# Home loads of the last group but one, issued chunk by chunk between the weight loads of the last group's first tiles

## What was changed

`results` takes a list of chunks. For group (1, 0) it is no longer called once with all four; SyncE calls it with chunk 0 ahead of the loads of tile 4's weights, with chunk 1 ahead of tile 5's, with chunk 2 ahead of tile 6's and with chunk 3 ahead of tile 7's. Loads, bytes and semaphores are the same; only their order in SyncE's list is another.

```diff
-            def results(l, g):
-
-                for u in range(Y_BUFS):
-                    sp.wait_ge(tile_sent[u], 16 * buffer_before(l, g + 1, u))
+            def results(l, g, of=range(GT // HOME_TILES)):
+
+                if 0 in of:
+                    for u in range(Y_BUFS):
+                        sp.wait_ge(tile_sent[u], 16 * buffer_before(l, g + 1, u))
                 last = min(GROUPS * l + g + 1, 2 * GROUPS - 1)
-                for c in range(GT // HOME_TILES):
+                for c in of:
                     at_least(sp, combined[c], 2 * (GROUPS * l + g))
...
-            results(1, 0)
             for s in range(-1, EXPERT_TILES):
+                if 1 <= s <= GT // HOME_TILES:
+                    results(1, 0, [s - 1])
                 step(1, 1, s)
                 if s == LOOP_FROM + X_BUFS:
                     stored(0)
```

## The computation

```python
# h: the tokens after layer 1's attention, 4096 x 128
weights, selected = phi_routing(h @ gate_w.T)          # two experts per token
for e in range(8):
    hid = silu(h @ w1[e].T) * (h @ w3[e].T)            # 128 -> 512
    out = out + wte[:, e:e + 1] * (hid @ w2[e].T)      # 512 -> 128
x = x + out
```

## Baseline

| | before |
|---|---|
| median of 3 runs | 964.6 us (955.02 to 966.97) |
| profiled execution | 965.51 us, span 963.7 us |
| PE busy | 790.0 us (82%) |
| VectorE busy | 595.9 us (62%) |
| DMA, mean over the span | 119 GB/s |
| mean granted TensorE clock | 0.933 |

### Its profile

How to read it: one execution, slowest core, us unless ns; L and a number is a source line. 1 busy time by engine, 2 the same in 40 slices (tenths; PEclk the granted TensorE clock), 3 DMA queues, 4 the chain that set the end, 5 groups by cost and what they waited for, 6 DMA issues and landing times.

```text
span 963.7 us, 17670 instructions
## 1 busy us (share of the span) xinstructions
PE 790.0 (82%) x5680; PEld 694.5 (72%) x5681; DVE 595.9 (62%) x1637; ACT 299.0 (31%) x725; POOL 411.7 (43%) x407
## 2 busy tenths in 40 slices
PE   5999977998998789678778676398898798699990
PEld 2676745775888789576778675378888788699990
DVE  5456658754654866476855758868468667554343
ACT  2324431232443233134333331333234333121211
POOL 2111120104426463366535662445337556366652
PEclk9999989999999899899999997598999999799996
DMA  8000012002326354742224454313246565788754
GB/s 288 1 1 1 1 44 61 12 19 62 104 64 184 104 163 104 239 120 66 75 67 124 124 139 142 84 55 113 83 123 185 172 192 164 247 237 247 227 167 136
DMA packets 89821, 114.20 MB, mean 119 GB/s; under 512 B 10896, under 2 KB 64016, under 8 KB 89360
## 3 DMA queue, kind: packets, MB, share of 16 engines
q1 hardware_dynamic: 79760, 92.75, 32.0%
q0 software_dynamic: 9984, 20.47, 7.9%
HBM read 96.66 MB, written 16.52 MB: 117 GB/s over the span
## 4 chain that ended last, share of the span: by engine, by line
PE 55%; DVE 23%; DMA 7%; ACT 5%; issue 5%; POOL 4%; SPq 1%; DVEq 0%; POOLq 0%; ACTq 0%
PE PS L792 16%; PE PS L784 7%; PE PS L883 5%; PE PS L907 5%; PE PS L896 3%; PE PS L854 3%; PE PS L920 3%; DVE act_g L1448 3%; DMA home<-tile_y,home_at 2%; DMA tile_x<-rows,token_at 2%; DVE stats L1463 2%; PE PS L955 2%; DMA normedT<-home 2%; DVE X L1777 2%; POOL rstd L664 1%
## 5 line engine op out<-in xcount | busy, mean ns | idle before, releaser
L792 PE MATMUL PS<-tile_xT,weights_mem 128*128 128x128 f32 x2184 | 299.8, 285 | 43.1 <-DVE act_g L1448 33.2
L792 PEld LDWEIGHTS PS<-tile_xT,weights_mem 128*128 128x128 f32 x2184 | 280.0, 200 | 53.9 <-issue 45.4
L653 POOL DMA_INDIRECT home<-tile_y,home_at x156 | 160.9, 1031 | 253.8 <-ACT tile_y L1193 194.0
L633 POOL DMA_INDIRECT tile_x<-rows,token_at x156 | 157.5, 1009 | 126.0 <-DVE home_at L1622 58.5
L784 PE MATMUL PS<-expert_mem,hidT 128*128 x1092 | 154.4, 283 | 3.4 <-DVE hidT L1451 1.9
L784 PEld LDWEIGHTS PS<-expert_mem,hidT 128*128 128x128 f32 x1092 | 139.4, 198 | 5.7 <-issue 5.3
L1448 DVE SCALAR_TENSOR_TENSOR act_g<-act_g,PS 128x384 f32<-128x384 f32 (+1 forms) x117 | 69.5, 594 | 83.9 <-ACT act_g L1206 83.4
L1206 ACT ACTIVATE act_g<-PS 128x384 f32<-128x384 f32 (+1 forms) x117 | 61.4, 525 | 142.4 <-PE PS L792 141.8
L1451 DVE SCALAR_TENSOR_TENSOR hidT<-act_g,PS 128x384 f32<-128x384 f32 (+1 forms) x117 | 70.0, 598 | 10.8 <-PE PS L792 6.9
L1193 ACT ACTIVATE tile_y<-PS 128x128 f32<-128x128 f32 x117 | 32.5, 278 | 118.5 <-PE PS L784 118.5
L883 PE MATMUL PS<-attention_mem 128*128 128x512 f32 x128 | 64.5, 631 | 4.8 <-ACT attention_mem L1193 4.8
(11 more groups left out here) (240 smaller groups left out, 1100.1 us busy)
## 6 DMA issues: line engine op xcount, KB each, us to landing
weights_mem<-in_wg SPq DMA_DIRECT2D x78, 256.0 KB
weights_mem<-in_wu SPq DMA_DIRECT2D x78, 256.0 KB
weights_mem<-in_wg SPq DMA_DIRECT2D x78, 176.0 KB
weights_mem<-in_wu SPq DMA_DIRECT2D x78, 176.0 KB
rows<-routed SPq DMA_DIRECT2D x4, 1024.0 KB, 6.0
normedT<-home SPq DMA_DIRECT2D x16, 256.0 KB, 4.5
routed<-home SPq DMA_DIRECT2D x16, 256.0 KB, 5.4
tile_x<-rows,token_at POOLq DMA_INDIRECT x156
```

The lines of the kernel that those rows point to most:

```text
L633: pool.indirect_dma_start(tile_x[:, t % X_BUFS, :], None, rows[l][g], bass.IndirectOffsetOnAxis(ap=token_at[:, n % 2, t:t + 1], axis=0)).t ...
L653: pool.indirect_dma_start(home[l][g], bass.IndirectOffsetOnAxis(ap=home_at[:, n % 2, t:t + 1], axis=0), tile_y[:, t % Y_BUFS, :], None).th ...
L792: mm = nc.tensor.matmul(bank(tile_banks(alone, c % 2)[m], j * P, (j + 1) * P), weights_mem[:, c % W_BUFS, m, j * P:(j + 1) * P], tile_xT[: ...
```

## On the chip

New time over old: 0.9933, so faster.

| | before | after |
|---|---|---|
| median | 962.64 us (20 runs, 955.02 to 968.97) | 956.47 us (20 runs, 950.83 to 965.27) |
| ratio, 95% interval | | 0.9933 [0.9913, 0.9953] |
| span of the profiled execution | 963.7 us | 955.7 us |
| mean granted TensorE clock | 0.933 | 0.939 |

The medians differ by 6.2 us, 0.7%: faster, and within 2%.

The account below looks back on a forecast made before the run. Where the change acts, TensorE was taken to wait for weights behind SyncE's home loads. 6 us of wait plus 2 us of clock, less 1 us of VectorE waits, gave 7 us: 957.6 us, range 953 to 963.

Parts of the forecast that it names:

- The wait for tile 4's weights: Last group, TensorE before tile 4: weights land near 830, about 6 us earlier, leaving 1 to 2 us idle of 7.24.
- The rival of a slower kernel: Shared queue: tile 4's weights still land near 834, each chunk holds VectorE and TensorE 2 us or more; 967 us.
- The clock: TensorE from tile 4: clock falls less, giving back up to 1.8 us on products, some on down product; 2 us summed.
- the waits for VectorE: Tiles 4 to 7: chunks 1 to 3 hold in-order VectorE and the next tile's transposed copy, costing 1 us.
- tiles 4 to 7 at 3.4 us each: Last group on TensorE: 3.4 us per tile rather than the later 2.8, tile 8 near 843.5 instead of 850.72.
- chunks 2 and 3: Home loads of group (1, 0): these chunks land at about 834 and 837 us, after chunk 1 at about 831.
- The rate of 285 GB/s: DMA queue when full: 2 MB home, 2 MB weights, gathers and scatters take some 15 us from 822.4.
- The reason given for the clock: TensorE before tile 4: an idle of 1 to 2 us is too short for the clock to fall as far.
- The lead: From tile 8 on, PE is full at 224 GB/s of DMA, so the time gained holds to the end.

## Review

### Why the prediction was right

The main cause of the gain: before, SyncE issued all eight home loads of group (1, 0), which bring its experts' results back, 2 MB in four chunks of two loads, ahead of tile 4's weights, so these were issued 7 us later than they could be and TensorE stood idle for 7.24 us. With two of the eight ahead, the second weight load is issued at 824.16 us instead of 831.02, and tile 4 starts 3.24 us after tile 3 instead of 10.19. The measured gain is 6.2 us (956.47 against 962.64); the forecast was 7 us (957.6 against 964.6), with a range of 953 to 963. The mechanism was right; that the sum came so close is in part luck, since two of its parts missed by about 1 us each, in opposite directions.

- The wait for tile 4's weights was forecast to shrink by 6 us, to 1 or 2 us. TensorE's idle ahead of tile 4 was only 0.29 us, and that step is 6.95 us shorter, 1 us more than forecast. The rest of this account hangs on it, and two runs bear it out. With three quarters of each home load's bytes left out and the order unchanged, the stretch from the start of tile 3's products to the start of tile 8's fell from 24.81 to 18.46 us, much as the reorder made it 18.20. With the other three chunks all placed ahead of tile 5's weights, tile 5 waited 4.15 us, and the kernel took 960.82 us, a ratio of 0.9992 [0.9964, 1.0019] to the kernel before.
- The rival of a slower kernel, weights of tile 4 still landing near 834 since the queue is shared, did not come: tile 4's products had started by 829.26.
- The clock was forecast to give back 2 us, and the waits for VectorE to take 1 us, with tiles 4 to 7 at 3.4 us each: together 1 us to the good. They came to 0.35 us to the bad, and this is the part of the sum that was mis-sized. The clock itself did what was forecast: it stayed at 1.00, and tile 4's gate and up products took 2.02 us instead of 3.78 and the down product behind them 1.15 instead of 1.92. But the step from tile 4 to tile 5 shortened by only 1.05 us, since TensorE then waited 0.48 us for a gather and 0.63 us ahead of the down product, and VectorE copied tile 5's rows only after its adds of chunk 1, which had waited 0.80 us to land. The next two steps were longer than before by 1.40 us. Tiles 4 to 7 took 3.74 us each (829.26 to 844.22). The Trainium skill, "TensorE: Matmul & The Clock Gate", section "What's actually happening", has two states of this clock, 1.2 and 2.4 GHz; the trace agrees, with a clock of 0.50 and 16 products in 3.78 us against 1.00 and 1.95 us.
- The waits were too small in the sum because transfers took longer than forecast. Chunk 1 was ready at 830.8 us, as forecast, but chunks 2 and 3 only at 835.2 and 838.7 instead of 834 and 837. The rate of 285 GB/s, which the forecast took for a full queue, was no ceiling: the windows from 830 to 840 us moved 349 and 360 GB/s. It is the transfers more than the adding: with a quarter of the home bytes the stretch was 15.51 us, with a quarter of the adds 17.36, against 18.20 with neither (one trace each).
- The reason given for the clock, that an idle of 1 to 2 us is too short for it to fall as far, was not put to the test by the changed kernel, whose idle ahead of tile 4 was 0.29 us. With the small home loads in the old order, an idle of 1.91 us was followed by a clock of 0.50 from 827 us on, and the products took 2.90 us, less than the 3.78 us behind the idle of 7.24, but a clear fall.
- The lead was forecast to hold to the end. It grew a little: 6.5 us at tile 8 (850.72 to 844.22), 7.4 us at the last tile (936.42 to 929.03), 8.0 us in the span. Only 6.2 us is shown by 20 runs of each, so the last 1.5 us are not put down to the change.

The loads of SyncE and GpSimd share the transfer time as well. The Trainium skill, "DMA: Bandwidth & Descriptors", section "Issuing engines are not separate DMA queues", says that transfers started by different engines run on the same 16 DMA engines and interleave. The trace fits this: in the changed kernel GpSimd's gather held TensorE for 0.48 us until 831.76, with a DMA share of 1.07 in the window from 830 to 835 us, and with a quarter of the home bytes in the same order no tile waited for a gather.

### What to carry to other kernels

An urgent load pays for what one queue issues ahead of it: here eight loads of 2 MB took 7.35 us to issue, and 3.65 us with a quarter of the bytes. Find the consumer's idle gap in the timeline, look up when its load was issued, and interleave the bulky, less urgent loads with the urgent ones, by who needs them when. Moving only the first urgent load handed the wait to the next (4.15 us at tile 5), so all consumers of the stretch have to be looked at. Once the gap is gone, the bulky loads' bytes still cost: of the 4.25 us that the stretch has above its undisturbed 13.95, 2.7 us went when three quarters of them were left out.

### What the hardware showed that was not expected

The seventh and eighth home load's issues took 3.15 and 0.97 us in SyncE's queue, while the others took about 0.5; with the bytes cut to a quarter the eight took 0.33 to 0.43 us each in the same order. So an issue can itself be held, and it holds what stands behind it. It is not a matter of the load's size alone: with the small loads in the new order, one of the last chunks' issues still took 2.02 us. The row gives the least, the median and the most of the two, in ns.

```profile
L542 SPq DMA_DIRECT2D routed<-home x2: 366/1190/2015, 825.9 to 826.4; - x2
```

No run here shows what holds it.

TensorE's clock fell after a wait of only 1.91 us, and not during it: it was 1.00 while TensorE waited (823.89 to 825.80) and 0.50 from 827 us, with the products under way, and these took 2.90 us instead of 1.95. With 4.15 us of idle the products took 3.78 us, as long as after 7.24 us. In the changed kernel the clock stayed at 1.00 through idles of 0.29, 0.48, 0.63 and 1.21 us.
